# The gated feed-forward with row chunks outside, gelu kept in PSUM, and up and down projections in turn

## What was changed

The feed-forward now runs in two passes of 8 heads; in a pass the row chunks are the outer loop and the 8 heads the inner one, with the cut weights of all 8 held in SBUF. Gathers and scatters move one head of one chunk each, 128 of each kind, to and from DRAM tensors that are split by chunk. Gelu writes back into PSUM, of which there are three up tiles in place of two, and the cuts of the hidden tile read PSUM. TensorE makes both halves of up for unit k, then both halves of down for unit k-1, and each half of down waits for its own half of the hidden tile. The cuts of the weights are shared: ScalarE makes the high part, VectorE and GpSimd one low part each. From unit 75 on, two groups of four transposes of the result go between the halves of down, through one PSUM tile that ScalarE and VectorE empty in turn; the separate last part is gone, and 22 of the 128 groups come behind the last unit. SyncE issues loads and stores of this work in the order shown. The permutation's rows are prepared during attention.

```diff
-    x1t_dram = nc.dram_tensor("x1t_scratch", [D, ROWS], F32).ap()
-    zt_dram = nc.dram_tensor("zt_scratch", [D, ROWS], F32).ap()
+    x1t_dram = [nc.dram_tensor(f"x1t_scratch{c}", [D, COLS], F32).ap() for c in range(NC)]
+    zt_dram = [nc.dram_tensor(f"zt_scratch{c}", [D, COLS], F32).ap() for c in range(NC)]
...
+            "rows_of": [keep.enter_context(nc.sbuf_tensor(f"rows_of{h}", [P, 1], I32)) for h in range(H)],
         }
-        attention(nc, x, ctx_in, mask, g_x, g_f, consts, x1t_dram)
-        feed_forward(nc, up, down, perm, consts, x1t_dram, stat_dram, zt_dram)
-        transpose_back(nc, consts, zt_dram, out)
...
+        feed_forward(nc, up, down, consts, x1t_dram, stat_dram, zt_dram, out)
...
+                    b = u // NPAIR
+                    sp.dma_start(x1t_view[b // 2][n & 3, gg][:, :, b % 2 * SQ:(b % 2 + 1) * SQ],
...
+    HELD = 8
     UNITS = H * NC
+    PASS = HELD * NC
     WCOLS = 2 * M
+    RING = 8
+    ZF, ZT = 8, 4
+    ZROWS = COLS // ZT
+    ZBEGIN = 11
+    ITEMS = NC * 2 * ZT
...
-        mean_w = sb("mean_w", [P, ROWS])
-        rstd_w = sb("rstd_w", [P, ROWS])
-        xg = [sb(f"xg{i}", [P, ROWS]) for i in range(2)]
+        rows_of = consts["rows_of"]
+        mean_w = [sb(f"mean_w{i}", [P, COLS]) for i in range(2)]
+        rstd_w = [sb(f"rstd_w{i}", [P, COLS]) for i in range(2)]
+        xg = [sb(f"xg{i}", [P, COLS]) for i in range(RING)]
...
-        w_hi = [sb(f"w_hi{i}", [P, WCOLS], F32R) for i in range(2)]
-        w_lo = [sb(f"w_lo{i}", [P, WCOLS], F32R) for i in range(2)]
+        w_hi = sb("w_hi", [P, HELD, WCOLS], F32R)
+        w_lo = sb("w_lo", [P, HELD, WCOLS], F32R)
...
-        hid = [sb(f"hid{i}", [P, MC, COLS]) for i in range(2)]
...
+        z_in = [sb(f"z_in{i}", [P, ZF, COLS]) for i in range(2)]
+        z_out = [sb(f"z_out{i}", [ZROWS, ZF * P]) for i in range(4)]
+        up_ps = [es.enter_context(nc.psum_tensor(f"up_ps{i}", [P, 2, 512], F32)) for i in range(3)]
         dn_ps = es.enter_context(nc.psum_tensor("dn_ps", [P, 512], F32))
-
-        perm_in = sem("perm_in")
+        z_ps = es.enter_context(nc.psum_tensor("z_ps", [P, 512], F32))
...
+        def head_of(k):
+            return k // PASS * HELD + k % HELD
+
+        def chunk_of(k):
+            return k % PASS // HELD
+
+        def row_of(k):
+
+            return k // HELD
+
+        def heads_cut_at(k):
+
+            if k < HELD - 2:
+                return (k + 2,)
+            return (k - (PASS - HELD + 2) + HELD,) if 0 <= k - (PASS - HELD + 2) < HELD else ()
+
+        def groups_at(k, part):
+
+            n = (k - PASS - ZBEGIN) * 2 + part
+            return (n,) if 0 <= n < ITEMS * 2 else ()
+
+        def item(w):
+
+            return w // (2 * ZT), w // ZT % 2, w % ZT
...
+            def load_z(c, fh):
+
+                if fh == 0:
+                    for e in range(HELD):
+                        sp.wait_ge(scattered[e], 16 * (NC + c + 1))
...
                 if c > 0:
+                    sp.wait_ge(z_turned, ((c - 1) * 2 + fh + 1) * ZT * 2)
+                sp.dma_start(z_in[fh][:, :, :],
+                             zt_dram[c].rearrange("(f p) c -> p f c", p=P)[:, fh * ZF:(fh + 1) * ZF, :]
+                             ).then_inc(z_loaded[fh], 16)
...
+                load_z(c, 0)
+                load_z(c, 1)
+                for w in range(c * 2 * ZT, (c + 1) * 2 * ZT):
+                    store_item(w)
+                    if w % (2 * ZT) == ZT - 1 and c + 3 < NC:
+                        load_stats(NC + c + 3)
...
+            def gather(k):
+                if k >= RING:
+                    pool.wait_ge(scattered[k % RING], 16 * (k // RING))
+                pool.indirect_dma_start(
+                    out=xg[k % RING][:, :], out_offset=None, in_=x1t_dram[chunk_of(k)],
+                    in_offset=bass.IndirectOffsetOnAxis(ap=rows_of[head_of(k)][:, :].bitcast(U32), axis=0),
+                ).then_inc(gathered[k % RING], 16)
+
+            def scatter(k):
+                pool.wait_ge(z_done, k + 1)
+                pool.indirect_dma_start(
+                    out=zt_dram[chunk_of(k)],
+                    out_offset=bass.IndirectOffsetOnAxis(ap=rows_of[head_of(k)][:, :].bitcast(U32), axis=0),
+                    in_=xg[k % RING][:, :], in_offset=None,
+                ).then_inc(scattered[k % RING], 16)
...
+            def cut_down(head):
+
+                at = slice(M, WCOLS)
+                pool.wait_ge(w_hi_done, head * 2 + 2)
+                pool.tensor_tensor(w_lo[:, head % HELD, at], w_raw[head & 1][:, at],
+                                   w_hi[:, head % HELD, at].bitcast(F32), ALU.subtract).then_inc(w_lo_down, 1)
...
+            for k in range(4):
+                gather(k)
+            for c in range(1, NC):
+                deviation(c)
+            cut_down(0)
+            normalize(0)
+            cut_down(1)
+            normalize(1)
+            normalize(2)
+            for k in range(UNITS):
+                if k >= 2:
+                    scatter(k - 2)
+                if k + 4 < UNITS:
+                    gather(k + 4)
+                for head in heads_cut_at(k):
+                    cut_down(head)
+                if k + 3 < UNITS:
+                    normalize(k + 3)
+            scatter(UNITS - 2)
+            scatter(UNITS - 1)
...
+            def go_up(k, half):
+                head, slot, par = head_of(k), k % HELD, k & 1
+                q = k * 2 + half
+                if half == 0:
+                    if chunk_of(k) == 0:
+                        pe.wait_ge(w_hi_done, head * 2 + 1)
+                        pe.wait_ge(w_lo_up, head + 1)
+                    pe.wait_ge(x_cut, k * 2 + 2)
+                if q >= 3:
+                    pe.wait_ge(hid_lo_done, q - 2)
+                for i in range(2):
+                    m = half * 2 + i
+                    dst = up_ps[q % 3][:, i, 0:COLS]
+                    w = slice(m * P, (m + 1) * P)
+                    pe.matmul(dst, w_hi[:, slot, w], x_hi[par][:, :], start=True, stop=False)
+                    pe.matmul(dst, w_hi[:, slot, w], x_lo[par][:, :], start=False, stop=False)
+                    last = pe.matmul(dst, w_lo[:, slot, w], x_hi[par][:, :], start=False, stop=True)
+                last.then_inc(up_done, 1)
+
+            def go_down(k, half):
+                head, slot, par = head_of(k), k % HELD, k & 1
+                if half == 0:
+                    if chunk_of(k) == 0:
+                        pe.wait_ge(w_hi_done, head * 2 + 2)
+                        pe.wait_ge(w_lo_down, head + 1)
+                    if k >= 1:
+                        pe.wait_ge(z_done, k)
+                pe.wait_ge(hid_lo_done, k * 2 + half + 1)
+                for m in (half * 2, half * 2 + 1):
                     w = slice(M + m * P, M + (m + 1) * P)
-                    pe.matmul(dn_ps[:, 0:COLS], w_hi[hh][:, w], hid_hi[par][:, m, :], start=(m == 0), stop=False)
-                    pe.matmul(dn_ps[:, 0:COLS], w_hi[hh][:, w], hid_lo[par][:, m, :], start=False, stop=False)
-                    last = pe.matmul(dn_ps[:, 0:COLS], w_lo[hh][:, w], hid_hi[par][:, m, :], start=False,
+                    pe.matmul(dn_ps[:, 0:COLS], w_hi[:, slot, w], hid_hi[par][:, m, :], start=(m == 0), stop=False)
+                    pe.matmul(dn_ps[:, 0:COLS], w_hi[:, slot, w], hid_lo[par][:, m, :], start=False, stop=False)
+                    last = pe.matmul(dn_ps[:, 0:COLS], w_lo[:, slot, w], hid_hi[par][:, m, :], start=False,
                                      stop=(m == MC - 1))
                 last.then_inc(down_done, 1)
 
...
+            def turn(n):
+
+                c, fh, i = item(n // 2)
+                pe.wait_ge(z_loaded[fh], 16 * (c + 1))
+                if n >= 1:
+                    pe.wait_ge((z_dve, z_act)[n & 1], (n + 1) // 2)
+                for f in range(4):
+                    last = pe.transpose(z_ps[0:ZROWS, f * P:(f + 1) * P],
+                                        z_in[fh][:, (n & 1) * 4 + f, i * ZROWS:(i + 1) * ZROWS], ident[:, :])
+                last.then_inc(z_turned, 1)
+
+            for k in range(UNITS + 1):
+                if k < UNITS:
+                    go_up(k, 0)
+                    go_up(k, 1)
+                for part in range(2):
+                    if k >= 1:
+                        go_down(k - 1, part)
+                    if k < UNITS:
+                        for n in groups_at(k, part):
+                            turn(n)
+            for n in LATE:
+                turn(n)
...
+        def z_copy_act(act, n):
+            w = n // 2
+            act.wait_ge(z_turned, n + 1)
+            if w >= 4:
+                act.wait_ge(z_stored[w % 4], 64 * (w // 4))
+            act.activation(z_out[w % 4][:, 0:4 * P], z_ps[0:ZROWS, :], ACT.Copy).then_inc(z_act, 1)
...
+            def cut(head):
+
+                act.wait_ge(weights_in[head & 1], 32 * (head // 2 + 1))
+                if head >= HELD:
```

(285 more changed lines are left out.)

98 lines of the change are left out of this document (17 added, 81 removed).

## The computation

```python
def _L0_xattn_ref(q, k, v, start_pos, mask):      # 8 KV heads, 4 query heads each, head size 64
    scores = jnp.einsum('bsgrd,btgd->bgrst', xq, xk) / math.sqrt(HEAD_DIM)
    scores = scores + mask
    probs = jax.nn.softmax(scores.astype(jnp.float32), axis=-1).astype(q.dtype)
    out = jnp.einsum('bgrst,btgd->bsgrd', probs, xv)
    return out.reshape(b, s, N_HEADS * HEAD_DIM)

def _L0_ffn_ref(x, up, down, perm):
    unperm = jnp.argsort(perm)
    t = x.reshape(b * l, Dm)
    t = t[:, perm]
    t = t.reshape(b * l, h, d)
    t = jnp.einsum('bhd,hdm->bhm', t, up)
    t = jax.nn.gelu(t, approximate=False)
    t = jnp.einsum('bhm,hmd->bhd', t, down)
    t = t.reshape(b * l, h * d)
    t = t[:, unperm]
    return t.reshape(b, l, Dm)
x = x + jnp.tanh(g_xattn[0]) * _L0_xattn_ref(_layernorm(x, axis=-1), ctx_1024, ctx_1024, 0, mask_SxS2_ff0)
x = x + jnp.tanh(g_ffn[0]) * _L0_ffn_ref(_layernorm(x, axis=-1), L0_ffn_up, L0_ffn_down, L0_ffn_perm)
```

## Baseline

| what | value |
|---|---|
| time, median of 3 executions | 2935.19 us (2931.3 to 2936.57) |
| the profiled execution, its time | 2936.36 us |
| the profiled execution, its span | 2934.6 us |
| busy in the span | PE 2608.8, DVE 2216.8, ACT 1924.3, POOL 1415.5 us |
| mean granted TensorE clock | 0.965 |
| loads of z_in from the scattered tensor | 28 of 1024.0 KB, median 16.4 us from issue to landing |
| moved by the gathers and scatters of GpSimd | 58.72 MB in 4608 packets |

### Profiler output for the unedited kernel

The page is one execution under the profiler, slowest core; times in us unless marked ns, Lnnn a source line. Parts: engine busy times, 40 slices in busy tenths (PEclk is TensorE's granted clock), DMA queues, the critical chain, the costliest instruction groups (busy, mean ns, idle before and its releaser), DMA issues. The chain is left out here.

```text
span 2934.6 us, 66646 instructions
## 1 busy us (share of the span) xinstructions
PE 2608.8 (89%) x23812; PEld 1925.4 (66%) x23812; DVE 2216.8 (76%) x4099; ACT 1924.3 (66%) x3679; POOL 1415.5 (48%) x1055
## 2 busy tenths in 40 slices
PE   4999999999999999999999999936888888889654
PEld 3666666666666666666666666625777777778554
DVE  3878878778787787887887878734999999999422
ACT  2777777777777777777777777713565656656311
POOL 3454444444444444444444444335767677676200
PEclk9999999999999999999999999967999999999867
DMA  8142332413324323244133232122213222221499
GB/s 119 35 67 46 68 62 50 70 44 68 69 43 71 60 53 66 48 64 73 39 74 60 52 64 49 27 65 77 105 68 114 82 89 82 89 102 62 147 354 344
DMA packets 607363, 243.83 MB, mean 83 GB/s; under 512 B 448880, under 2 KB 597232, under 8 KB 599280
## 3 DMA queue, kind: packets, MB, share of 16 engines
q1 hardware_dynamic: 597104, 152.08, 26.3%
q0 software_dynamic: 4608, 58.72, 5.1%
q10 hardware_dynamic: 5376, 29.37, 2.6%
HBM read 151.99 MB, written 88.11 MB: 82 GB/s over the span
## 5 line engine op out<-in xcount | busy, mean ns | idle before, releaser
L616 DVE CUSTOM_DVE_ANT_0 neg_scores<-s_ps,mask_sb 128x750 f32<-128x750 f32 x896 | 809.0, 934 | 388.9 <-PE s_ps L424 388.2
L535 ACT ACTIVATE probs_t<-pt_ps 125x384 f32<-125x384 f32 x1344 | 606.5, 485 | 398.1 <-PE pt_ps L434 397.4
L463 PE MATMUL o_ps<-probs_t,values 125*64 125x512 f32 (+1 forms) x3072 | 675.6, 554 | 1.0 <-ACT probs_t L535 1.0
L434 PEld LDWEIGHTS pt_ps<-ident,probs_b 64*125 64x125 f32 x5376 | 329.7, 186 | 310.3 <-issue 310.3
L979 ACT ACTIVATE hid<-up_ps 128x896 f32<-128x896 f32 x256 | 235.6, 920 | 353.5 <-PE up_ps L944 327.6
L366 POOL TENSOR_TENSOR att<-att,row_inv 128x512 f32<-128x512 f32 (+1 forms) x128 | 123.8, 967 | 702.1 <-DVE row_inv L642 636.6
L526 ACT ACTIVATE probs_a<-neg_scores,neg_max 128x750 f32<-128x750 f32 x448 | 411.9, 919 | 59.4 <-DVE neg_max L616 39.9
L1004 DVE TENSOR_TENSOR hid_lo<-hid,hid_hi 128x896 fp32r<-128x896 f32 x256 | 409.9, 1641 | 47.0 <-ACT hid_hi L985 45.7
L526 ACT ACTIVATE probs_b<-neg_scores,neg_max 128x750 f32<-128x750 f32 x448 | 407.9, 911 | 19.2 <-DVE neg_max L616 18.8
L434 PE MATMUL pt_ps<-ident,probs_b 64*125 64x64 f32 x5376 | 391.3, 279 | 2.4 <-issue 2.4
L434 PEld LDWEIGHTS pt_ps<-ident,probs_a 64*125 64x125 f32 x5376 | 335.6, 186 | 76.8 <-issue 63.1
(11 more groups left out here) (81 smaller groups left out, 4075.2 us busy)
## 6 DMA issues: line engine op xcount, KB each, us to landing
x_raw<-in_x_dram SPq DMA_DIRECT2D x256, 112.0 KB, 3.8
x1t_scratch<-x1t_sb SPq DMA_DIRECT2D x128, 224.0 KB, 3.2
z_in<-zt_scratch SPq DMA_DIRECT2D x28, 1024.0 KB, 16.4
out_dram<-z_out ACTq DMA_DIRECT2D x112, 256.0 KB, 6.3
values<-in_ctx_dram SPq DMA_DIRECT2D x64, 375.0 KB
keys<-in_ctx_dram SPq DMA_DIRECT2D x256, 92.0 KB
keys<-in_ctx_dram SPq DMA_DIRECT2D x256, 1.8 KB
w_raw<-in_L_ffn_up_dram SPq DMA_DIRECT2D x16, 256.0 KB, 2.8
```

Of the source, the lines that this page charges most:

```text
L434: last = pe.transpose(pt_ps[pt_bank(gg, half)][0:TT, t * DH:(t + 1) * DH], src[rows, t * TT:(t + 1) * TT], ident[rows, rows])
L463: last = pe.matmul(o_ps[rows, 0:width], values[slot][:, t, rows], probs_t[c][gg][:, :, t, :], start=(t == 0), stop=(t == NT - 1))
L535: act.activation(probs_part(j, gg, half), turned_part(gg, half), ACT.Copy).then_inc(pt_act, 1)
L616: dve.tensor_tensor_reduce(out=neg_scores[gg][:, :], in0=s_ps[gg][:, 0:T], in1=mask_sb[:, j, :], scale=-1.0, scalar=3.0e38, op0=ALU.add, o ...
```

## Measured

The edit saved 3.4% of the run time.

| | before | after |
|---|---|---|
| median time | 2934.56 us (2931.3 to 2936.57, 4 executions) | 2833.77 us (2829.91 to 2836.1, 4 executions) |
| ratio to before | 1 | 0.9656, 95% interval 0.964 to 0.9673 |
| span of the profiled execution | 2934.6 us | 2828.1 us |

A forecast was written before the change was run, and what follows sets the result against it. VectorE was taken as the limit before, GpSimd at 5.3 us a unit in the first pass after, with TensorE near at 5.05. 1932 + 45 + 339 + 446 + 50 = 2812 us; predicted 2815 us, range 2770 to 2870.

The forecast's parts named there:

- a cut of about 1.1 us: VectorE's cut of the hidden tile: with one operand in PSUM, about 1.1 us against 1654 ns on average before.
- The steady unit: Feed-forward's first pass: 5.3 us a unit, set by GpSimd with its waits; 64 units, 339 us, against 368.
- The sum of filling and first pass: Feed-forward's start: filling falls from about 84 to 45 us by earlier gathers and statistics; first pass takes 339 us.
- The transposes' price: Second pass: eight transposes add 1.3 us a unit; 53 units take about 6.2 us, 11 take 5.3: 387 us.
- The wait for the chunk's load: Second pass: load issued behind the last store, 8 to 12 us long; about 9 us for six chunks, 5 for the first.
- The move of the transposes: Kernel's end: the separate 183 us leave; a scatter, a load, 22 groups and a store remain, about 50 us.
- The slower side: Small gathers and scatters hold GpSimd nearer 2 us each: 7.3 us a unit, end at about 2960 us; chance of slower 0.04.
- the sum of 2812: Whole kernel: attention's end 1932, filling 45, first pass 339, second pass 446 and end 50 us.

## Afterwards

### Why the prediction was right

**The main cause.** VectorE's cut of the hidden tile reads one operand from PSUM. With both in SBUF it took 1.65 us on average, since VectorE and GpSimd held each other up; with one in PSUM it takes 1.08 us (1.072 to 1.093 over all 256), whatever GpSimd does. GpSimd's operations shortened too, from 1.58 to 1.19 us for the multiplication. VectorE was the limit at 5.75 us a unit (one head of one chunk of rows); now TensorE is, busy for 100 of 100 us, at 5.04 us in the first pass. The prediction had this step: a cut of about 1.1 us. With gelu written to SBUF again and nothing else undone, the cut took 1.66 us and the kernel 2918.9 us, against 2833.8 changed and 2934.6 before. So 85 of the 101 us hang on that operand, given the rest of the change; what it would bring alone was not run.

The Trainium skill, "SBUF — State Buffer", section "Who interferes with whom", states that a VectorE instruction with two SBUF inputs contends with a GpSimd instruction that reads SBUF, by an exclusive lock, and one with at most one SBUF input, outside the 2-port modes, doesn't. The trace agrees: 2.47 us beside GpSimd's subtraction with both inputs in SBUF, 1.08 us with the operand in PSUM.

**The steady unit.** The prediction said 5.3 us for the first pass, limited by GpSimd, with its two operations at about 1.4 us. This step missed. They took 1.17 and 1.19, so GpSimd was busy for 89 of 100 us, and TensorE's 24 matmuls, which the prediction had at 5.05 us, set the pace. VectorE was busy for 99 of 100 us in that pass as well, since its low part of x, with both inputs in SBUF, took 1.26 us there; but in a second pass without transposes it was busy for 72, and the unit was 5.00 us all the same. The sum of filling and first pass was still near, by luck: 384 us forecast, and the pass ended at about 2318 us, 386 after the 1932 us that the prediction has for attention's end. The 14 units that also cut the weights of a head took longer than the rest (nine cuts of the hidden tile in the 32 us from 2286, 7.1 us a unit, with VectorE full); the forecast had no term for them, and 5.3 in place of 5.04 paid for it.

**The transposes' price.** The prediction priced a unit with eight transposes at 6.2 us, by 0.16 us a transpose. Its own terms don't add up to that: 5.3 and 1.3 are 6.6, and TensorE's 5.05 and 1.3 are 6.35. The 1.3 was too high as well. The tile of sixteen transposes from which it comes ran at a lowered clock in part, and one of the kernel before at the full clock took 1.97 us in place of 2.57 (the granted clock is the third number from the end):

```profile
2808.40:2811.00 2.60, 2.56 (x16) 2.32 (x16) 0.93 (x2) 0.72 (x1) 0.00 (x0) 0.75 1.06 350
2920.70:2922.70 2.00, 1.93 (x16) 1.69 (x16) 0.03 (x1) 0.00 (x0) 0.00 (x0) 1.00 1.20 327
```

In the changed kernel seven such units between two waits took 40.4 us, 5.77 each, where a unit without transposes took 5.00. Over 53 units 5.77 is some 23 us less than the 6.2 forecast.

**The wait for the chunk's load.** The prediction found it in SyncE's order and gave it 9 us a chunk, from a load of 8 to 12 us that no row showed. The loads took 11.0 us from issue to landing (median). The six waits between chunks were 69.1 us, 11.5 on average: in one of them, SyncE, still busy with the stores, issued the load 1.7 us after TensorE had begun to wait, and it came 9.7 us later. The clock fell meanwhile, and TensorE's granted clock was 0.70 in the 7 us after that wait. From wait to wait a chunk took 60.2 us (first transposes from 2442.5 to 2743.5 us, five chunks), which is eight units of 5.77 us and 14 us more. This is the term that was sized too small, by 5 us in each of six chunks, 30 us, and the transposes' price hid most of it: the second pass took some 457 us in place of 446. With the load issued two stores earlier, the wait was 1.4 us, the clock stayed at 1.00, and the kernel took 2760.9 us: the wait and what hangs on it cost 73 us.

**The move of the transposes.** The prediction took the separate 183 us off and put back 1.3 us in each of 53 units, the waits, and 50 us behind the last unit. That end took 53 us. Its own terms made the move nearly even, against a second pass at the first one's pace: 446 + 50 = 496 us interleaved, 339 + 183 = 522 separate, 26 us saved. Measured it was nothing: with the separate last part put back behind the new feed-forward the kernel took 2832.1 us, against 2833.8. What the shorter end saved, 130 us, went into the six chunks' 14 us, 84 us, and 0.77 us in each of 53 units, some 41 us. With the load two stores earlier the interleaved kernel is 71 us faster than the separate one (2760.9 against 2832.1), so most of what the move lost lay in the order of SyncE's work.

**The slower side.** That a small gather or scatter holds GpSimd for 2 us didn't come: they took 1.00 and 1.16 us in the first pass, at an eighth of the row length.

The total was 2815 us forecast and 2833.8 measured, within 2770 to 2870. The profiled execution ended at 2828.1 us, 16 us behind the sum of 2812: 2 us came from filling and first pass, 11 from the second pass, 3 from the end. The cause of the gain was forecast rightly; that the total came so near is in part luck, as errors of some 17 us cancelled in the first pass, and of 23 and 30 us in the second.

### What to carry to other kernels

Where VectorE and GpSimd both work on SBUF tiles, an intermediate that can stay in PSUM for the next VectorE operation takes that operation out of their contention and speeds GpSimd as well (1.66 to 1.08 us and 1.77 to 1.19 us here). Work moved beside a loop is worth only what its loads allow: a load issued behind the last store of the former round came 11.5 us late in every round here, and moving it two stores forward was worth 73 us. Take the price of an operation from a row at the clock at which it will run. Measure a move of work against the same new loop with the work left outside, since the gain of a faster loop otherwise hides that the move gave nothing.

### What the runs showed of the hardware

- With gelu in SBUF, VectorE's cut took 1.08 us beside GpSimd's issue of a scatter, and 2.47 us where it met GpSimd's subtraction. GpSimd's multiplication behind it took 1.89 us. The delay goes both ways and comes in whole operations.
- The cost of an indirect DMA to GpSimd hardly depended on the length of its rows: 1.06 us for 128 rows of 3584 elements, 1.00 us for 128 rows of 448. Over whole runs the averages of the gathers and of the scatters lay between 0.98 and 1.37 us, the highest for the scatters of the run with gelu in SBUF.
- While TensorE waited for 11.4 us its granted clock fell: it was 0.61 in the wait and 1.00 in the units behind. Four transposes took 1.10 us after the wait and 0.60 before. With waits of 1.4 us the clock stayed at 1.00.
